# Last batch's odd expert pairs through ScalarE and TensorE, other fillers, and a new order of work

## The diff under test

- For the last batch VectorE combines only expert pairs 0 and 2, into the same places as in the other batches. ScalarE scales pairs 1 and 3, as for the others, and TensorE adds the four scaled pieces of each token tile by matmuls with the identity (last_gated_sum); total adds that sum from PSUM. The statistics of batch 2's last norm come before total(3).
- The experts wait for x1's high part at their start; the product with its low part comes last, with a wait of its own in the first tile.
- ones adds its 1 by a matmul over 128 rows (ones times 1/128) where it used one row; fillers use these two constants. There are nine warming matmuls where there were eight, and they come ahead of ones(0). fill_front(5) is new; the other fillers are moved and renumbered (fill_tail 3, 4, 2, 2 and 1 where it was 2, 2, 3 and 7).
- The orders of all engines but SyncE are written anew. On ScalarE keys_out(1) and mask() move ahead of inputs(0), and key_rows(0) ahead of values(0); on TensorE lin_keys(1) moves ahead of inputs(0), and at the end by_token(3) ahead of experts(2, 0); on GpSimd key_constants(2) and bias_constants() move ahead of rotary(1).

```diff
@@ -120,7 +120,8 @@
         w_expert = cut["w_expert"]
         eps_t = sb("eps_t", [P, 1])
         neg_one = sb("neg_one", [P, 1])
-        ones_b = sb("ones_b", [1, T], BF16)
+        ones_b = sb("ones_b", [P, P], BF16)
+        part_b = sb("part_b", [P, T], BF16)
         ident_b = sb("ident_b", [P, P], BF16)
         above_b = sb("above_b", [P, G * P], BF16)
...
@@ -506,16 +509,26 @@
         def _(pe):
             mm = nc.tensor.matmul
 
-            fill_b = ones_r[:, :].bitcast(BF16)
+            def filler(bank_):
+
+                mm(bank_.rearrange("p (n x) -> p n x", n=2), ones_b[:, :], part_b[:, :].unsqueeze(1).to_broadcast([P, 2, T]),
+                   start=True, stop=True)
 
             def fill(n):
 
                 for _ in range(n):
-                    mm(PV[:, :], fill_b[:, 0:P], fill_b[:, :], start=True, stop=True)
+                    filler(PV[:, :])
 
             def warm_up():
-                pe.wait_ge(consts_set.sem, consts_set.at(0))
+                pe.wait_ge(one_set.sem, one_set.at(0))
+                pe.wait_ge(part_set.sem, part_set.at(0))
                 fill(WARM)
+
+            def fill_front(n):
+
+                pe.wait_ge(den_max.sem, den_max.at(0))
+                for _ in range(n):
+                    filler(SA[0][:, :])
 
             def fill_late(n):
 
@@ -526,14 +539,12 @@
 
                 pe.wait_ge(m_ready.sem, m_ready.at(LAST))
                 for _ in range(n):
-                    mm(MA[:, :], fill_b[:, 0:P], fill_b[:, :], start=True, stop=True)
+                    filler(MA[:, :])
 
             def ones(j):
 
-                if j == 0:
-                    pe.wait_ge(one_set.sem, one_set.at(0))
                 for bank_ in LIN[j][0:2]:
-                    mm(bank_[:, 0:T], ones_b[:, 0:P], ones_b[:, 0:T], start=True, stop=False)
+                    mm(bank_[:, 0:T], ones_b[:, :], part_b[:, :], start=True, stop=False)
 
             def lin_projections(j):
 
@@ -790,19 +801,31 @@
                         last._wait_ge(x1T_ready.sem, x1T_ready.at(b))
                 last.then_inc(gl_ready.sem, 1)
 
+            def last_gated_sum(n):
+
+                if n == 0:
+                    pe.wait_ge(lg_ready.sem, lg_ready.at(LAST - 1))
+                for t in range(NT):
+                    for i in range(2):
+                        last = mm((MC, PV)[t][:, 0:D], ident, gated[:, 2 * n + i, t, :],
+                                  start=(n, i) == (0, 0), stop=(n, i) == (1, 1))
+                        if t == 0 and i == 0:
+                            last._wait_ge(gated_ready.sem, gated_ready.at(LAST, n + 1))
+                if n == 1:
+                    last.then_inc(last_sum_ready.sem, 1)
+
             def experts(b, ep):
 
                 if ep == 0:
-                    pe.wait_ge(x1_lo_ready.sem, x1_lo_ready.at(b))
+                    pe.wait_ge(x1_hi_ready.sem, x1_hi_ready.at(b))
                 if b == 0 and ep == 0:
                     pe.wait_ge(w_lo_set.sem, w_lo_set.at(0))
                     pe.wait_ge(bias_lo_set.sem, bias_lo_set.at(0))
 
                 last_b, last_ep = expert_bank_user(b, ep)
-                if last_b is not None and (last_b == LAST or last_ep % 2 == 0):
+                if last_b is not None and last_ep % 2 == 0:
                     for t in range(NT):
-                        pe.wait_ge(acc_ready[t].sem,
-                                   acc_ready[t].at(last_b, 2 * last_ep + 2 if last_b == LAST else last_ep + 2))
+                        pe.wait_ge(acc_ready[t].sem, acc_ready[t].at(last_b, last_ep + 2))
                 elif last_b is not None:
                     pe.wait_ge(gated_ready.sem, gated_ready.at(last_b, last_ep // 2 + 1))
                 if b == 0 and ep == 0:
@@ -814,13 +837,15 @@
                 for t in range(NT):
                     dst, cols = expert_bank(b, ep)[:, t * EW:(t + 1) * EW], slice(ep * EW, (ep + 1) * EW)
                     mm(dst, ones_r[:, 0:P], eb_st[:, cols], start=True, stop=False)
-                    for part, w_part in ((0, 0), (1, 0), (0, 1)):
+                    for part, w_part in ((0, 0), (0, 1), (1, 0)):
                         last = mm(dst, x1_hl[b % 2][:, part, t * P:(t + 1) * P], w_hl[:, w_part, cols],
-                                  start=False, stop=(part, w_part) == (0, 1))
+                                  start=False, stop=part == 1)
+                        if ep == 0 and t == 0 and part == 1:
+                            last._wait_ge(x1_lo_ready.sem, x1_lo_ready.at(b))
                 last.then_inc(ex_ready.sem, 1)
 
+            warm_up()
             ones(0)
-            warm_up()
             lin_projections(0)
             ones(1)
             fill(1)
@@ -828,27 +853,27 @@
             lin_scores(0)
             lin_denominators(0)
             lin_output(0, 0)
+            lin_projections(1)
             lin_output(0, 1)
-            lin_projections(1)
-            fill(3)
+            lin_keys(1)
             inputs(0)
             fill(2)
             first_queries_keys()
             values(0)
             lin_scores(1)
-            lin_keys(1)
+            value_bias_turned()
             lin_denominators(1)
+            lin_output(1, 0)
             inputs(1)
-            lin_output(1, 0)
+            lin_output(1, 1)
             queries_keys(1)
-            lin_output(1, 1)
-            fill(2)
+            fill_front(5)
             a_unit(0, 0, 0)
             a_unit(0, 0, 1)
...
             b_unit(3, 3, 1)
             b_unit(3, 3, 2)
-            experts(1, 2)
             x1_turned(2)
             experts(1, 3)
             logits(2)
             weighted(3, 2)
             weighted(3, 3)
-            experts(2, 0)
+            fill_tail(3)
             by_token(3, 0)
             by_token(3, 1)
+            experts(2, 0)
+            context_turned(3)
             experts(2, 1)
-            context_turned(3)
-            fill_tail(2)
             output(3)
             experts(2, 2)
             experts(2, 3)
+            fill_tail(4)
+            x1_turned(3)
             fill_tail(2)
-            x1_turned(3)
-            fill_tail(3)
             logits(3)
-            fill_tail(7)
+            fill_tail(2)
             experts(3, 0)
             experts(3, 1)
             experts(3, 2)
             experts(3, 3)
+            fill_tail(1)
+            last_gated_sum(0)
+            last_gated_sum(1)
 
...
@@ -1215,132 +1242,134 @@
             key_features(0)
             lin_v(0)
             keys_out(0)
+            query_features(1)
+            key_features(1)
             root0(0)
-            key_features(1)
+            keys_out(1)
             lin_v(1)
-            query_features(1)
+            mask()
             inputs(0)
             root0(1)
             high_parts(0)
+            key_rows(0)
             values(0)
-            key_rows(0)
-            keys_out(1)
             inputs(1)
-            mask()
+            root0(2)
             high_parts(1)
             value_bias()
-            root0(2)
             values(1)
             maxima_rounded(0, 0)
+            maxima_rounded(0, 1)
             exps(0, 0)
             exps(0, 1)
+            inputs(2)
             exps(0, 2)
-            maxima_rounded(0, 1)
             exps(0, 3)
-            inputs(2)
+            high_parts(2)
...
             x1_copy(3)
+            x1_high(3)
             root3(1)
-            x1_high(3)
             norm3(1)
             root2(2)
             gate_exps(3)
             norm2(2)
+            gate_experts(3, 0)
+            gate_experts(3, 1)
+            root3(2)
             root2(3)
-            root3(2)
             norm3(2)
             root3(3)
 
@@ -1573,7 +1602,7 @@
 
             def combine(b, ep):
 
-                first = ep * (2 if b == LAST else 1)
+                first = ep
                 if ep == 0:
                     dve.wait_ge(gate_ready.sem, gate_ready.at(b))
                     if b > 0:
@@ -1598,6 +1627,13 @@
 
                 for t in range(NT):
                     dve.wait_ge(acc_ready[t].sem, acc_ready[t].at(b))
+                if b == LAST:
+                    for t in range(NT):
+                        last = vec.tensor_tensor(acc[:, t, 0, :], acc[:, t, 1, :], (MC, PV)[t][:, 0:D], ALU.add)
+                        if t == 0:
+                            last._wait_ge(last_sum_ready.sem, last_sum_ready.at(0))
+                    last.then_inc(moe_ready.sem, 1)
+                    return
                 vec.tensor_tensor(acc[:, :, 0, :], acc[:, :, 1, :], gated[:, 0, :, :],
                                   ALU.add)._wait_ge(gated_sum_ready.sem, gated_sum_ready.at(b)).then_inc(moe_ready.sem, 1)
 
@@ -1611,11 +1647,7 @@
                 aggregate(st3[b // LAST], mv3[b // LAST], st3_ready, mv3_ready, b)
 
             def statistics2(b):
-                if b == LAST:
-                    dve.wait_ge(acc_ready[0].sem, acc_ready[0].at(b, E))
```

(159 more changed lines are left out.)

139 lines of the change are left out of this document (69 added, 70 removed).

## The program it belongs to

```python
# linear attention over time, H = 64
q, k, v = phi(x @ W_q), phi(x @ W_k), x @ W_v          # phi = elu + 1
S_t, z_t = cumulative sums of k_t v_t^T and of k_t
x = layernorm(x + (S_t q_t / max(z_t . q_t, 1e-6)) @ W_o)
# second block
xh = x.reshape(B, 256, 16, 8);  r = rope(xh)
q, k, v = r @ Wq.T + bq, r @ Wk.T + bk, x @ Wv.T + bv
ctx = causal_softmax(q k^T / sqrt(8)) v                 # 16 heads of 8
x1 = layer_norm(x + ctx @ out_proj_w.T + out_proj_b) * ln1_w + ln1_b
gates = softmax(x1 @ gate_w.T + gate_b)                 # 8 experts, the top two are kept
moe = sum over the two of gates * (x1 @ expert_w[e].T + expert_b[e])
x2 = layer_norm(x1 + moe) * ln2_w + ln2_b
out = layernorm(x + x2)
```

## Where the time went without the edit

| | |
|---|---|
| median of 3 runs | 125.59 us (125.21 to 125.8) |
| profiled execution, its own time | 125.54 us |
| span of its slowest core (core 4) | 123.9 us |
| spans of the 8 cores | 121.2 to 123.9 us |

### Its profile

One profiled execution on the slowest core, in us unless ns is written; L12 is line 12 of the kernel. 1 busy time (PEld: TensorE's weight loads), 2 busy tenths in 40 slices (PEclk: granted clock), 3 DMA queues, 4 the chain that ended last, 5 costly groups with the idle time before them and its releaser, 6 DMA issues.

```text
span 123.8 us, 2774 instructions; the slowest of 8 cores (121.2 to 123.9 us)
## 1 busy us (share of the span) xinstructions
PE 106.2 (86%) x855; PEld 80.6 (65%) x855; DVE 95.8 (77%) x399; ACT 69.8 (56%) x178; POOL 69.3 (56%) x79
## 2 busy tenths in 40 slices
PE   4997998698879999999999999999999988989000
PEld 1347577575448776786876889778789886649000
DVE  4355997069999798799879998786857768988981
ACT  4041451523137879596865626888789866663060
POOL 7999109993037317999730507796388926244000
PEclk9999999869999999999999999999999999999975
DMA  3989906415200053000531000000000001001002
GB/s 66 247 235 298 303 36 157 108 34 148 75 8 4 22 142 101 1 8 3 145 86 29 5 3 3 3 0 5 3 3 3 5 0 42 0 0 45 0 0 85
DMA packets 6032, 7.61 MB, mean 61 GB/s; under 512 B 657, under 2 KB 4865, under 8 KB 6018
## 3 DMA queue, kind: packets, MB, share of 16 engines
q1 hardware_dynamic: 5730, 7.18, 21.3%
q10 hardware_dynamic: 288, 0.26, 0.9%
HBM read 3.66 MB, written 0.52 MB: 34 GB/s over the span
## 4 chain that ended last, share of the span: by engine, by line
PE 40%; DVE 24%; ACT 9%; issue 6%; SPq 6%; POOL 5%; DMA 3%; ACTq 3%; DVEq 0%; POOLq 0%
SPq L441 5%; DVE bank L1474 4%; PE bank L514 4%; PE bank L818 3%; PE bank L717 3%; PE bank L582 3%; DVE mx L1486 3%; DVE x_in L1587 3%; ACTq L1085 3%; PE bank L546 3%; ACT shared L1185 2%; PE bank L723 2%; PE bank L680 2%; PE bank L638 2%; ACT u_lin L1193 2%
## 5 line engine op out<-in xcount | busy, mean ns | idle before, releaser
L1133 ACT ACTIVATE shared<-bank 128x512 f32<-128x512 f32 x48 | 27.0, 593 | 8.9 <-PE bank L717 6.3
L1880 POOL TENSOR_SCALAR_AFFINE_SELECT shared<-shared 128x1024 f32<-128x1024 f32 x16 | 17.4, 1090 | 17.1 <-ACT shared L1133 17.1
L1474 DVE CUSTOM_DVE_ANT_0 bank<-bank,pack 128x256 f32<-128x256 f32 x64 | 25.5, 448 | 1.6 <-PE bank L680 1.6
L818 PE MATMUL bank<-w_hl,x_hl 128*128 128x256 f32 x96 | 15.7, 281 | 0.0
L680 PE MATMUL bank<-k_st,q_st 128*128 128x512 f32 x32 | 14.1, 446 | 0.7 <-DVE mx L1474 0.7
L717 PE MATMUL bank<-q_st,k_st 128*128 128x256 f32 x64 | 13.7, 308 | 0.2 <-DMA q_st<-m_r 0.2
L818 PEld LDWEIGHTS bank<-w_hl,x_hl 128*128 128x128 f32 x96 | 13.6, 189 | 0.0
L1486 DVE TENSOR_REDUCE mx<-bank 128x4 f32<-128x512 f32 x16 | 11.0, 686 | 2.4 <-PE bank L677 2.4
L1049 ACT ACTIVATE ve<-mv,eps_t 128x2 f32<-128x2 f32 x16 | 4.6, 289 | 13.0 <-DVE mv L1408 12.8
L742 PE MATMUL bank<-shared,v_aug 128*32 128x256 f32 x128 | 10.6, 391 | 0.3 <-POOL shared L1880 0.3
L717 PEld LDWEIGHTS bank<-q_st,k_st 128*128 128x128 f32 x64 | 9.8, 189 | 1.6 <-issue 1.0
(11 more groups left out here) (151 smaller groups left out, 243.1 us busy)
## 6 DMA issues: line engine op xcount, KB each, us to landing
q_st<-hl SPq DMA_DIRECT2D x12, 128.0 KB
k_st<-hl SPq DMA_DIRECT2D x20, 64.0 KB
pack<-params SPq DMA_DIRECT2D x1, 588.0 KB, 10.7
pack<-params SPq DMA_DIRECT2D x1, 513.0 KB, 7.9
x_in<-x SPq DMA_DIRECT2D x2, 256.0 KB, 7.6
pack<-params SPq DMA_DIRECT2D x1, 512.0 KB, 11.4
out<-u_lin SPq DMA_DIRECT2D x4, 128.0 KB, 1.8
pack<-params SPq DMA_DIRECT2D x1, 449.0 KB, 9.2
```

The costliest lines, as they stand in the source:

```text
L818: last = mm(dst, x1_hl[b % 2][:, part, t * P:(t + 1) * P], w_hl[:, w_part, cols], start=False, stop=(part, w_part) == (0, 1))
L1133: run(dst, src, ACT.Exp, scale=SCALE)._wait_ge(b_ready.sem, b_ready.at(s, slot + 1)).then_inc(b_used.sem, 1)
L1474: return vec.tensor_tensor_reduce(scores, scores, cut["above"][:, T - cols:T], 1.0, LOWEST, ALU.add, ALU.max, dst)
L1880: gp.affine_select(out=blocks, in_=blocks, compare_op=ALU.is_ge, fill=0.0, base=0, pattern=[[0, 2 * G], [1, P]], channel_multiplier=-1)._w ...
```

## On the chip

Change in run time: -1.0%.

The changed kernel takes 124.26 us (median of 5 runs, 123.88 to 124.5) against 125.55 us: a ratio of 0.990 with an interval of 0.9877 to 0.9922, so 1.3 us or 1.0% faster. The forecast was 122.7 us, a gain of 2.9 us. The time lies in the forecast range, and the gain is under half of the one forecast.

What follows compares the result with a forecast made beforehand. Bound in turn by a chain of small steps to about 28 us, TensorE from 45 to 100 us, VectorE from 112.7 us. 125.6 - 1.7 - 1.1 - 0.4 = 122.4 us, taken as 122.7; range 121.0 to 124.8 us.

Steps and rivals of the forecast that it cites:

- moving the key copy ahead takes 3.50 us of issues off the path to the first score unit: Front: second pair's key copy and mask() ahead of ScalarE's four issues; start 24.8 to 25.5 us, was 27.0; net about 1.7 us.
- That should keep most of the clock: Front: with the key copy ahead of the issues, TensorE should keep most of its clock; no size of its own.
- The ninth warming matmul costs 0.2 to 0.4 us, and the issues come some 0.5 us later, behind the mask: Front: costs of the new order, one added warming matmul and issues delayed behind mask(), within the net 1.7 us.
- The TensorE-bound middle hands it on: Middle, TensorE busy 53.7 of 55 us from 45 to 100 us: passes on the front's net gain of about 1.7 us.
- The tail: 1.1 us: End: eight combines instead of sixteen, ScalarE's eight products in 2.2 us, batch 2's statistics already done; saves 1.1 us.
- Experts need no longer wait for the low part, and batch 3 turns its context one pair earlier: 0.4 us: Experts no longer wait for POOL's low part, and batch 3's context turns one expert pair earlier; together 0.4 us.
- The other side, 126.5 us,: Rival: first rotary products and transfers 1.5 us late, fillers ahead of real work, 2 us middle waits; 126.5 us; slower 0.06.

## Review

### Why the prediction missed the size

The direction was right, and the time of 124.26 us lies between the 121.0 and 124.8 us given. The gain is 1.3 us where 2.9 us were forecast. **The measured gain has two causes of about the same size.** The first is the end of the kernel, the tail (the last batch's odd expert pairs through ScalarE and TensorE, batch 2's statistics earlier): behind the last gate product every core is 0.6 us shorter (5.7 to 5.8 us became 5.1 to 5.2 us), because for the last batch VectorE does eight products instead of sixteen and, thanks to experts that start before x1's low part is there, the others are ready in time. With the old tail put back into the changed kernel (all sixteen products on VectorE) half a per cent is lost: a ratio of 0.9951 instead of 0.9900. The second is the rest of the change, the new orders and fillers, worth the other half per cent in that same run. Where it comes from is read off the traces and not shown by a run of its own: the cores whose TensorE clock fell in the front lose less there, 9.0 to 9.2 us instead of 9.7 to 9.8 us from batch 0's low parts to the first row maxima, so they no longer stand out. Over all executions, with the old front (the kernel before with the new tail alone, and with the tail and the early experts) the cores with a mean clock below 0.98 had a span 1.1 to 1.3 us above the others, in the changed kernel 0.2 us above them.

- **The forecast that moving the key copy ahead takes 3.50 us of issues off the path to the first score unit; start at 24.8 to 25.5 us instead of 27.0 us; net 1.7 us.** This is the step that failed. In place of these 1.7 us the whole change apart from the tail gave some 0.6 us (the ratio of 0.9951). The first score unit on the slowest core started at 26.76 us instead of 27.23 us, 0.5 us earlier, and averaged over the cores the first maxima start 0.4 us later (26.7 and 27.1 us). There were two mistakes. One was read off the diff too quickly: the same change puts key_rows(0) ahead of values(0), so the copy of batch 0's values went behind the issues in place of the keys, and inputs(1) waits for it. The other was the choice of core: I read the path on the slowest core, whose clock had fallen, and took the wait there for the limit everywhere. The kernel before has two kinds of cores. On 0, 2, 4 and 6 the four issues take 3.5 us and TensorE waits 1.10 to 1.12 us for the copy behind them, on 1, 3, 5 and 7 they take 2.93 to 2.95 us and it waits 0.54 to 0.57 us (issues, then TensorE's first work on the copied keys, on core 4 and on core 3):

```profile
18.58 3.50 ACTq L1085 DMA_DIRECT2D k_st<-hl  x4
22.86 1.02 PE L582 MATMUL bank<-shared 128*128 128x128 f32 x6 [1.11 <-ACT shared L1045]
...
18.53 2.93 ACTq L1085 DMA_DIRECT2D k_st<-hl  x4
22.25 0.91 PE L582 MATMUL bank<-shared 128*128 128x128 f32 x6 [0.54 <-ACT shared L1045]
```

  On the four cores of the second kind the first score unit starts 7.2 us behind the low parts. With the values copied first and the fillers in place TensorE still waits 0.90 to 1.14 us for the transfer of the stacked keys, and the unit starts 7.1 to 7.3 us behind the low parts: there the landing is the limit, and no order of the copies moves it. On cores 2 and 6, of the first kind but at full clock, it starts 7.6 us behind them, so the copy held it by only 0.4 us. The long way, 9.1 us, was on cores 0 and 4, where the clock had fallen too. On the slowest core of the changed kernel, whose low parts start at 19.2 us, the landing would come near 26.3 us (an estimate from these 7.1 us), so 24.8 us was out of reach.
- **That should keep most of the clock.** Wrong as stated: in the profiled executions the clock fell on two of eight cores before and on four of eight after. The wait for the values' copy came ahead of each fall, and with that wait gone and the fillers in place there was none. On core 0 of the changed kernel it is 0.74 us, and the stretch behind it runs at half speed (timeline of TensorE, then the same core by stretch):

```profile
21.48 0.66 PE L630 MATMUL bank<-pack,xh 128*128 128x128 f32 x2 [0.74 <-ACT v_aug L1138]
21.93 0.63 PE L634 MATMUL bank<-pack,q_in 128*128 128x128 f32 x2
22.36 1.49 PE L593 MATMUL bank<-shared 128*128 128x128 f32 x6
23.64 1.59 PE L649 MATMUL bank<-pack 128*128 128x256 f32 x4
25.07 1.24 PE L514 MATMUL bank<-part_b,ones_b 128*128 128x512 bf16 x5
```

```profile
18.00:24.00 6.00, 4.75 (x30) 4.20 (x27) 3.43 (x13) 1.36 (x4) 2.25 (x4) 0.78 0.63 130
24.00:30.00 6.00, 5.69 (x26) 3.62 (x26) 4.95 (x19) 1.39 (x4) 4.15 (x5) 0.94 0.34 89
```

  The six matmuls of L593 take 1.49 us here and 0.83 us on core 4. On such a core it is neither the landing nor the five fillers (fill_front(5)) that hold the first maxima, but VectorE's order: batch 1's low parts, which need the slow queries_keys(1), stand ahead of them. Without the fillers the maxima came 9.0 to 9.4 us behind batch 0's low parts on the cores whose clock fell, with them 9.0 to 9.2 us. With the two ScalarE pieces exchanged (values(0) ahead of key_rows(0)) all 16 cores of two profiled executions kept the full clock in this stretch, and the kernel took 123.69 us, a ratio of 0.9866 (0.9837 to 0.9895). With the fillers taken out as well the time went back to 124.77 us (0.9943).
  The Trainium skill, in TensorE: Matmul & The Clock Gate, section "HAM oscillation — how this bites in real kernels", tells of a kernel that falls back to the lower clock each time it waits for a transfer between two stretches of work. The traces agree in part: with the five fillers out and the values copied first TensorE waited 1.92 to 2.14 us for the stacked keys on all eight cores, and the clock fell on six of them (on core 6, after 2.03 us, to 0.82 in 24 to 30 us) and held on two.
- **The ninth warming matmul costs 0.2 to 0.4 us, and the issues come some 0.5 us later, behind the mask.** The first half was right: the first projections start at 5.95 us instead of 5.63 us. The second was not: the four issues start at 18.6 us on average with the new front and at 18.7 us with the old one. What comes 0.5 us later are batch 0's low parts, at 18.7 us on average (48 cores in six profiled executions with the new front) instead of 18.2 us (24 cores in three with the old one). The landing of the stacked keys comes some 7.2 us behind the low parts with either front, so these 0.5 us are lost on the cores where it is the limit.
- **The TensorE-bound middle hands it on.** Right for a shift, 84.6 to 84.7 us from the first maxima to the last gate product on all cores before. But the new orders did not leave it alone: 84.3 to 85.0 us on the cores at full clock after, 83.9 to 84.9 us on the others.
- **The tail: 1.1 us.** Right in kind, mis-sized: 0.6 us. ScalarE's eight products took 2.17 us, as forecast (2.2 us). Two terms were off. TensorE's last sums end 1.2 us after ScalarE's last product and total(3) takes another 0.5 us, so statistics began 4.26 us behind the gate product (112.40 and 116.66 us) and not 3.8 us; with all sixteen products on VectorE it was 4.61 us. And taking batch 2's statistics out of the way was worth 0.25 us and not 0.4 us: 0.88 us instead of 1.13 us from the statistics' start to last_center2.
- **Experts need no longer wait for the low part, and batch 3 turns its context one pair earlier: 0.4 us.** Neither shortened the way to the gate product, which from batch 3's last reciprocal (VectorE's first work on its context) takes 10.7 to 10.8 us before, the same with the tail and the early experts alone, and 11.0 to 11.1 us in the changed kernel. I booked the early experts as a small sum of their own; they were the condition of the tail. The tail change alone, in the old orders, took 125.5 us (ratio 0.9997), since ScalarE waited 0.54 us for the last expert pair and VectorE 1.21 us for the sum. With the experts begun on the high part added, and nothing else, it took 124.69 us (0.9939).
- **The other side, 126.5 us,** did not come. Its mechanisms were real but small: batch 0's low parts came 0.5 us later, not 1.5 us, and the middle lost up to 0.3 us on a core.

Open: why a core at full clock is also faster by some 0.8 us between the first maxima and the last gate product when the values are copied first; and why the clock falls on some cores and not on others that stood idle as long. The length of the wait does not decide it, but the time of it goes with it. In the three profiled executions with the new front and the values behind the issues, all ten cores whose low parts started by 18.5 us lost the clock, and all fourteen that started at 18.6 us or later kept it. With the values first, seven of 16 cores started by 18.5 us and none lost it.

### What to carry to other kernels

Where each core of one program can lose its clock or not, read a path on all cores before pricing it: the shortest spacing that several cores repeat (here 7.8 to 7.9 us from low parts to first maxima, on four of eight) is the limit that a new order meets, and the slowest core may show another one. Work moved off the last engine of a chain only pays if its inputs are early enough; look at when the last input comes ready against the engine that will now use it, and count the two parts as one term. When a copy is moved ahead of a row of transfer issues, look which copy is now behind them.

### What the runs showed of the hardware

- The same program, in one execution, keeps TensorE's full clock on some cores and loses it on others after nearly the same wait: in the changed kernel 0.74 us of waiting (core 0) was followed by a clock of 0.78 in 18 to 24 us, 0.90 us (core 4) by 1.00. The way to the first maxima is 9.0 to 9.2 us on the cores where it fell and 7.8 to 8.2 us on the others; in the kernel before 9.7 to 9.8 us against 8.3 us on the cores with an equal wait.
- Waits of about half a microsecond can be short enough: in three profiled executions with the old front the clock fell on six of the twelve cores that waited 1.10 to 1.12 us for a copy, and on none of the twelve that waited 0.54 to 0.57 us.
- Fillers can be free and still worth 0.8%: five 512-column matmuls inside a wait for a transfer made the difference between a ratio of 0.9866 and one of 0.9943.
- Four transfer issues in ScalarE's queue take 2.9 to 3.5 us, and the copy behind them started only when they were through, in the kernel before and in the changed one. In the kernel before they took 3.5 us on cores 0, 2, 4 and 6 and 2.93 to 2.95 us on cores 1, 3, 5 and 7.
